# Row maxima of the second attention turned per half unit, and the scores 12 slots behind them

## The chip, the cores and the metric

One core of one Trainium2 chip runs the whole program in one launch. The metric is the device time of that launch in microseconds (us). The kernel before took 1307.47 us (median of 2 runs, 1306.88 to 1308.05).

## What is computed

Two layers on `x` of 8 sequences x 512 tokens x 128 channels, all in f32. Each layer adds to x an attention output times the SiLU of an expert network's output. Only the second layer's attention is rewritten by the change; of the first layer and of the rest of the second the order of work alone changes.

```python
xn = _layernorm(x)
s = _L0_attn_ref(xn, ...)            # windows of 10 and 20 tokens, then an FFN
g = _silu(_L0_ffn_ref(xn, ...))      # 8 experts, top 2, and one shared expert
x = x + s * g
xn = _layernorm(x)
s = _L1_attn_ref(xn, ...)            # 16 heads of 8, full softmax attention over 512 tokens
g = _silu(_L1_ffn_ref(xn, ...))      # 8 experts, top 2
x = x + s * g

# inside _L1_attn_ref
q_mag, k_mag = softplus(q), softplus(k)
q_embed = stack([q_mag * cos(qp), q_mag * sin(qp)])     # 16 numbers per head and token
k_embed = stack([k_mag * cos(kp), k_mag * sin(kp)])
scores = einsum('bhsd,bhtd->bhst', q_embed, k_embed) / D ** 0.5
attn = softmax(scores)
out = einsum('bhst,bhtd->bhsd', attn, v)
```

## The kernel before

**Orders.** No loop decides which instruction comes next on an engine. `plan0` (layer 0) and `plan1` (layer 1) write one list of named items with a slot each; every engine sorts the list by slot plus that engine's offset for the item's kind, from the hand-set tables `MOVED` and `MOVED1`, and runs its own items in that order. In `plan1` a kind with `_first` is the same item ahead of slot `BLOCKS_AT` = 158. An engine runs its list strictly in order; where an item waits for a semaphore, everything behind it on that engine waits too. That holds for SP, which issues most DMAs.

**Layer 0.** For each of 8 sequences a window attention (`window`, `qk`, `less`, `even`, `mul0`, `mul1`, `tail`), and between them 31 expert passes (`pair`, `gate`, `clip`, `silu`, `act`, `down_e`, `yev`): 8 of the shared expert on tokens in place, and 23 on tokens sorted by expert. `route` 0 to 6 works out on VectorE (and one matmul pair, `route` 4) where each token goes; then GpSimd's 64 `send` scatter the tokens to HBM, SP loads the sorted rows once all have landed, and the sorted passes begin. GpSimd also does the windows' products from the third sequence on, behind the sends.

**The second attention.** A unit is half a sequence's heads (8 heads): 16 units of 16 slots each. Scores are computed twice.
- `max`: PE (line 861) computes scores with queries on the partitions, two matmuls a slot, and VectorE (line 1758) takes the row maximum of each, one instruction a slot, into `MX`. Slot f holds the f-th such pair, 0 to 255.
- `turn` and `minus`: once a unit's 16 slots are reduced, PE transposes `MX` (line 868), ScalarE writes the negated maxima's high part to `M2`, VectorE the low part (line 1765), and SP copies both by four DMAs as rows 62, 63 and 126, 127 of the queries `QS` (`turn` in SP's part).
- `scores` and `pv`: LEAD slots behind, PE (line 899) computes the scores again, transposed, with the negated maximum added by those rows; ScalarE takes the exponential of 128x1024 into `P`; PE (line 881) multiplies by the values. There are only two PSUM banks for these scores, so a slot's matmuls wait for the exponential of the slot before.
- `oe`, `oq`, `ot`, `out`, `wo`: the output of four heads is turned, normalised, projected.

**Feeding it.** For sequence b, `embed` (slots 32b-20 on): `qk`/`qkev` (projections, and ScalarE's evictions into `EH` and `MAG`, lines 1095 and 1096), `exp` and `ln` on ScalarE, `mag` on GpSimd, `hilo` (ScalarE the high parts into `EH`, GpSimd the low parts into `MAG`). `stack(u)` is SP's copy of a unit's queries and keys from `EH` and `MAG` into slot u % 3 of `QS` and `KS`: twelve DMAs of 128 KB, four QS and four KS from `EH`, then two and two from `MAG`. It waits until `hilo` has made them, and until unit u-3 has had its last `pv`. Both units of a sequence copy from the same `EH` and `MAG`, so the first eviction of the next sequence waits on ScalarE for the stacks of both (`relu_abs`, n == 2). `max` of a unit waits for its stack; `scores` for its negated maxima (`mst`).

**Places in the orders before.** `turn(u)` and `minus(u)` at slot 16u+16; `stack(u)` of u >= 3 at 16u-9, on SP moved by +5.3 ahead of slot 158 and by -2.5 behind it; the eviction `qkev(b, 2)` at 32b-20+0.9. At slot 158 the expert blocks of layer 1 come in one piece (145 us), and after them the rest of the attention, with `get1` (8 gathers of GpSimd), `sum1` and `mix1` of each finished sequence between.

Of the kernel before, what the change touches and what calls it, by code (L numbers as in the profile page):

```python
# [118 lines left out]

MOVED1 = {'DVE': {'norm_first': -1.2, 'mix1': 2.2, 'sum_first': -3.0, 'mix_first': -3.0, 'stats_first': -1.8, 'route_first': -4.3, 'hilo_first': 4.5}, 'POOL': {'hilo_first': 3.8, 'hilo': 3.4, 'get_first': -5.1, 'mag_first': 2.9, 'send_first': 1.8}, 'ACT': {'qkev_first': 0.9, 'sum1': 2.6, 'sum_first': -2.0, 'ln': -0.7, 'vev_first': 0.9, 'ln_first': -1.5, 'exp_first': 0.3, 'route_first': -4.9, 'exp': -1.4, 'scores_first': 0.3, 'woev': 2.4, 'woev_first': 1.1, 'oe_first': 0.1, 'hilo_first': 0.1, 'outev_first': 0.3}, 'PE': {'qk_first': 0.3, 'v_first': 0.8, 'qk': 0.6, 'oq_first': 0.5, 'route_first': -4.4, 'scores_first': 0.3, 'norm_first': -0.4, 'wo': 2.3, 'out_first': 1}, 'SP': {'mix1': 1.7, 'stack': -2.5, 'stack_first': 5.3}}


# [122 lines left out]
def turns1(plan):  # L249

    uses = []
    for what, *a in plan:
# [30 lines left out]
}


def build(nc, A):
    ctx = ExitStack()
    with ctx:
# [220 lines left out]
        def _(sp):  # L509
# [479 lines left out]
        def _(act):  # L989
# [172 lines left out]
            for what, *a in plan1("ACT"):  # L1162
# [39 lines left out]
                elif what == "vev":  # L1202
                    values(*a)
                elif what == "minus":
                    u = a[0]
                    src, _ = bank_filled(act, "turn", u)
                    if u >= 2:
                        act.wait_ge(sem[f"mst{(u - 2) % 3}"], 16 * 4 * ((u - 2) // 3 + 1))
                    go("mhi", M2[32 * (u % 2):32 * (u % 2) + 8, 0, :].bitcast(F32R), src[0:8], ACT.Copy, scale=-1.0)
# [162 lines left out]
        def _(dve):  # L1372
# [328 lines left out]
            for what, *a in plan1("DVE"):  # L1701
# [48 lines left out]
                elif what == "max":  # L1750
                    u, i = a
                    s = STEPS * u + i
                    hp, t, par = i // 8, i // 2 % 4, i % 2
                    if i == 0 and u >= 2:
                        dve.wait_ge(sem["one_full"], SHARED["turn", u - 2] + 1)
                    if par:
                        dve.wait_ge(sem["ms"], s + 1)
                        go("mx", dve.tensor_reduce(MX[:, u % 2, t].rearrange("p (o h) -> p o h", o=2)[:, :, hp],  # L1758
                                                   PS[:, s % 4 - 1:s % 4 + 1, :], AX.X, ALU.max))
                elif what == "minus":  # L1760
                    u = a[0]
                    src, free = bank_filled(dve, "turn", u)
                    dve.wait_ge(sem["mhi"], u + 1)
                    m2 = M2[32 * (u % 2):32 * (u % 2) + 8]
                    dve.scalar_tensor_tensor(m2[:, 1, :].bitcast(F32R), src[0:8], -1.0, m2[:, 0, :],
                                             ALU.mult, ALU.subtract).then_inc(free, 1)
# [106 lines left out]
```

## Time and profile before

| | |
|---|---|
| runs timed | 1308.05 and 1306.88 us, median 1307.47 |
| the profiled execution | 1298.58 us, of which the span from first to last instruction is 1296.4 us |
| PE, DVE, ACT, POOL busy | 934, 846, 711, 632 us |
| layer 0 | 0 to 448 us |
| second attention ahead of the expert blocks | 448 to 893 us |
| expert blocks | 893 to 1038 us |
| second attention behind them | 1038 to 1296 us |

Times in the rows are us from the span's start, and busy means an instruction of that engine is executing. In a timeline row stand the start, the length, the engine, the line and operation, what is written and read, and how many instructions were merged; in brackets how long the engine was idle before, and on what. SPq is SP issuing DMAs: the length is that of the issues, not of the transfers.

### The profile page before, as it was taken

Reading aid. Unit: us, or ns where it says so; the run is one execution under the profiler, and the core shown is the slowest. Engines: PE = TensorE matmul, PEld = TensorE weight load, DVE = VectorE, ACT = ScalarE, POOL = GpSimd, SP = SyncE. Lnnn points to the kernel's source line nnn. Section 1 sums busy time; section 2 is a strip of 40 time slices with the busy share of each in tenths; the row PEclk is TensorE's granted clock in tenths of the full one; section 3 lists DMA queues with packets and bytes.
Section 4 is the critical chain, followed back from the end, with each engine's and each line's share of the span. In section 5 each row is a group of like instructions: output and inputs, shape, how many; then the busy total and the mean of one; then the engine's idle time right before and its main releaser. Section 6 shows DMA issues by size and latency. Waiting matters only on the chain.

```text
span 1296.4 us, 16811 instructions
## 1 busy us (share of the span) xinstructions
PE 934.2 (72%) x5540; PEld 517.4 (40%) x5540; DVE 845.9 (65%) x1327; ACT 711.1 (55%) x1056; POOL 632.0 (49%) x612
## 2 busy tenths in 40 slices
PE   5476168777777524477777777778999977778874
PEld 5233135444444312122322222226999932323221
DVE  6588176766675545877678665745666676966851
ACT  3233136555544341557865767676555556676674
POOL 6367726776774264153530657653444345606220
PEclk7767589898888865568879899978999987898999
DMA  7614245544455119224123342536777551544500
GB/s 250 244 39 124 73 107 151 128 119 122 119 128 147 60 34 117 33 48 70 29 42 49 65 91 55 108 103 130 230 216 229 161 85 44 99 59 66 75 22 12
DMA packets 90643, 132.33 MB, mean 102 GB/s; under 512 B 14909, under 2 KB 54078, under 8 KB 90558
## 3 DMA queue, kind: packets, MB, share of 16 engines
q1 hardware_dynamic: 81886, 113.69, 37.2%
q0 software_dynamic: 8192, 16.79, 5.4%
q10 hardware_dynamic: 480, 0.79, 0.5%
q8 instruction: 44, 0.72, 0.2%
q14 instruction: 41, 0.34, 0.1%
HBM read 55.71 MB, written 33.03 MB: 68 GB/s over the span
## 4 chain that ended last, share of the span: by engine, by line
PE 32%; ACT 12%; DVE 8%; issue 5%; DMA 3%; SPq 2%; POOL 2%; ACTq 0%; DVEq 0%; POOLq 0%
ACT P L991 7%; PE PS L881 6%; PE PS L924 6%; PE PS L899 6%; PE PS L943 4%; PE PS L861 3%; DMA KS<-MAG 2%; SPq L514 2%; DVE MX L1758 2%; PE PS L847 2%; PE PS L686 1%; PE PS L681 1%; ACT MAG L991 1%; PE PS L906 1%; ACT MAG L1096 1%
## 5 line engine op out<-in xcount | busy, mean ns | idle before, releaser
L1758 DVE TENSOR_REDUCE MX<-PS 128x2 f32<-128x1024 f32 x256 | 308.5, 1223 | 126.8 <-PE PS L861 120.6
L991 ACT ACTIVATE P<-PS 128x1024 f32<-128x1024 f32 x256 | 261.9, 1023 | 145.8 <-PE PS L899 141.8
L899 PE MATMUL PS<-QS,KS 64*128 64x512 f32 x512 | 133.0, 515 | 89.0 <-ACT P L991 87.0
L881 PE MATMUL PS<-P,V 128*32 128x512 f32 x1024 | 158.7, 696 | 1.3 <-ACT P L991 1.1
L861 PE MATMUL PS<-KS,QS 62*128 62x512 f32 x512 | 131.9, 514 | 34.9 <-DVE MX L1758 25.5
L899 PEld LDWEIGHTS PS<-QS,KS 64*128 64x128 f32 x512 | 53.4, 204 | 204.1 <-ACT P L991 161.5
L1321 POOL DMA_INDIRECT A<-Y1D,POS x64 | 61.8, 966 | 100.4 <-DVE A L1495 69.5
L861 PEld LDWEIGHTS PS<-KS,QS 62*128 62x128 f32 x512 | 55.1, 213 | 117.2 <-DVE MX L1758 58.1
L780 PE MATMUL PS<-XST,WB 128*128 128x512 f32 x184 | 90.7, 617 | 2.7 <-issue 2.7
L1287 POOL DMA_INDIRECT XS0D<-XN,POS x64 | 66.1, 1033 | 44.5 <-issue 44.5
L1340 POOL DMA_INDIRECT XS1D<-XN,POS x64 | 61.5, 962 | 47.1 <-DVE MX L1758 36.6
L1321 POOL DMA_INDIRECT YG<-Y0D,POS x64 | 62.7, 980 | 39.4 <-DMA Y0D<-YE 19.1
L497 POOL TENSOR_TENSOR WS<-WS,QKV 128x400 f32<-128x400 f32 (+2 forms) x54 | 64.2, 1188 | 8.2 <-DMA WS<-WD 4.0
L991 ACT ACT_TABLE_LOAD x52 | 66.7, 1283 | 1.7 <-PEq L1864 0.7
L1350 POOL TENSOR_TENSOR MAG<-MAG,EH 128x1024 f32<-128x1024 f32 x12 | 28.4, 2370 | 79.1 <-ACT MAG L991 78.5
L991 ACT ACTIVATE TH<-PS 128x512 f32<-128x512 f32 (+1 forms) x60 | 35.8, 596 | 54.5 <-PE PS L924 54.3
L476 POOL TENSOR_TENSOR G<-QKV 128x400 f32<-128x400 f32 (+2 forms) x54 | 54.5, 1036 | 20.3 <-PE PS L731 11.4
L1680 DVE SCALAR_TENSOR_TENSOR SL<-TH,PS 128x512 f32<-128x512 f32 (+1 forms) x60 | 41.0, 683 | 34.5 <-ACT TH L991 34.5
L686 PE MATMUL PS<-IDENT,XS 128*128 128x128 f32 x172 | 29.0, 294 | 39.4 <-DMA XS<-XS0D 33.7
L1519 DVE TENSOR_REDUCE WO<-WS 128x130 f32<-128x1300 f32 (+1 forms) x16 | 36.6, 2287 | 29.5 <-POOL WS L497 29.4
L1360 POOL TENSOR_TENSOR WHP<-XN,WHP 128x704 fp32r<-128x704 f32 x20 | 34.2, 1709 | 43.8 <-ACT WHP L991 43.7
L1360 POOL TENSOR_TENSOR WH<-XN,WH 128x704 fp32r<-128x704 f32 x20 | 34.1, 1705 | 43.0 <-ACT WH L991 42.9
(230 smaller groups left out, 2080.3 us busy)
## 6 DMA issues: line engine op xcount, KB each, us to landing
XN<-in_w SPq DMA_DIRECT2D x40, 352.0 KB, 3.5
WS<-WD SPq DMA_DIRECT2D x64, 200.0 KB
QS<-EH SPq DMA_DIRECT2D x64, 128.0 KB, 4.2
KS<-EH SPq DMA_DIRECT2D x60, 128.0 KB, 5.8
WB<-in_wb SPq DMA_DIRECT2D x23, 322.0 KB, 3.0
XS<-XS0D SPq DMA_DIRECT2D x23, 256.0 KB, 4.1
Y0D<-YE SPq DMA_DIRECT2D x23, 256.0 KB, 4.3
XS<-XS1D SPq DMA_DIRECT2D x20, 256.0 KB, 4.2
```

The costliest lines, as they stand in the source:

```text
L497: eng.tensor_tensor(t, t, bc(v, [128, hi - lo, k, k], 2), ALU.mult))
L780: ins = pe.matmul(PS[:, 2 * pair + m, :], w[:, at:at + 128], x, start=True, stop=True)
L861: signal(pe.matmul(PS[:, s % 4, :], QS[rows, u % 3, hp, 128 * t:128 * t + 128], KS[rows, u % 3, hp, :], start=True, stop=True), "ms")
L881: ins = pe.matmul(PS[32 * a:32 * a + 32, 6, :], V[:, u // 2 % 2, k, at:at + 32], P[:, m % 2, a, :], start=k == 0, stop=k == NT - 1)
L899: signal(pe.matmul(PS[:, 4 + s % 2, :], KS[rows, u % 3, hp, 128 * k:128 * k + 128], QS[rows, u % 3, hp, :], start=True, stop=True), "st")
L924: ins = pe.matmul(out, WHS[j % 2][:, h, w, f:f + m], x[:, j % 2, at], start=n == 0, stop=n == 2)
L991: act.activation(*a, **k).then_inc(sem[name], 1)
L1287: pool.indirect_dma_start(XS0D, bass.IndirectOffsetOnAxis(POS[0][:, k, g:g + 1], 0), XN[:, g, :], None).then_inc(sem["sent"], 16)
L1321: pool.indirect_dma_start(dst[:, k, t, :], None, src, bass.IndirectOffsetOnAxis(pos[:, k, g:g + 1], 0)).then_inc(sem[name], 16)
L1340: pool.indirect_dma_start(XS1D, bass.IndirectOffsetOnAxis(POS[1][:, k, g:g + 1], 0), XN[:, g, :], None).then_inc(sem["sent1"], 16)
L1360: go("split_lo", pool.tensor_tensor(lo, RAW[:, j % 2, h], hi.bitcast(F32), ALU.subtract))
L1758: go("mx", dve.tensor_reduce(MX[:, u % 2, t].rearrange("p (o h) -> p o h", o=2)[:, :, hp], PS[:, s % 4 - 1:s % 4 + 1, :], AX.X, ALU.max))
```

## The change

- `LEAD` 20 becomes 12: `scores`, `pv` and all that hangs on them come 8 slots sooner against `max`.
- `turn` and `minus` are done per half unit (four heads, 8 slots): 32 of each, at slots 8, 16, 24 and so on, of 4 partitions x 512. Each has four SP DMAs still, of half the size, with four semaphores in turn, and PE's `scores` wait at each half.
- `MX` is laid out so that a half unit's four columns are side by side.
- Both offset tables are set anew. Of their entries these are spoken of below. Layer 0: `route` on VectorE 0 to -5 and on PE 0 to -6. Layer 1: SP `stack_first` +5.3 to +4.6, `stack` -2.5 to 0, `minus_first` 0 to +0.3; ScalarE `qkev_first` 0.9 to 0.8, `exp_first` 0.3 to -0.6, `ln_first` -1.5 to 0, `hilo_first` 0.1 to 3.1, `ln` -0.7 to -2.9, `hilo` 0 to -0.6; GpSimd `mag_first` 2.9 to 3.9, `hilo_first` 3.8 to 5.2, `hilo` 3.4 to 0.

`get1(5)` and `get1(6)` hang on LEAD and come 8 slots sooner too.

```diff
-LEAD = 20
+LEAD = 12
...
     for u in range(UNITS):
-        put(16 * u + 16, ("turn", u), ("minus", u))
         for g in range(2):
+            put(16 * u + 8 + 8 * g, ("turn", 2 * u + g), ("minus", 2 * u + g))
             at = LEAD + 16 * u + 9 + 8 * g
...
-            def turn(u):
+            def turn(w):
+                u, g = divmod(w, 2)
                 for part in range(2):
-                    sp.wait_ge(sem[("mhi", "m2")[part]], u + 1)
+                    sp.wait_ge(sem[("mhi", "m2")[part]], w + 1)
                     for par in range(2):
                         row = 64 * par + MROW + part
-                        at = 32 * (u % 2) + 4 * par
-                        load(QS[row:row + 1, u % 3].bitcast(F32), M2[at:at + 4, part, :], f"mst{u % 3}")
+                        at = 32 * g + 2 * par
+                        load(QS[row:row + 1, u % 3, 2 * g:2 * g + 2].bitcast(F32), M2[at:at + 2, part, :], f"mst{w % 4}")
...
-            def turn(u):
-                out, full = bank("turn", u)
-                pe.wait_ge(sem["mx"], STEPS // 2 * (u + 1))
+            def turn(w):
+                u, g = divmod(w, 2)
+                out, full = bank("turn", w)
+                pe.wait_ge(sem["mx"], STEPS // 4 * (w + 1))
                 for t in range(NT):
-                    ins = pe.transpose(out[0:8, 128 * t:128 * t + 128], MX[:, u % 2, t, :], IDENT[:])
+                    ins = pe.transpose(out[0:4, 128 * t:128 * t + 128], MX[:, u % 2, t, 4 * g:4 * g + 4], IDENT[:])
...
-                if i == 0:
-                    pe.wait_ge(sem[f"mst{u % 3}"], 16 * 4 * (u // 3 + 1))
+                if i % 8 == 0:
+                    w = 2 * u + g
+                    pe.wait_ge(sem[f"mst{w % 4}"], 16 * 4 * (w // 4 + 1))
```

## Rows read from the trace of the kernel before

**Rows 1.** The page, part 4: the chain that ended last, by engine

```profile
PE 32%; ACT 12%; DVE 8%; issue 5%; DMA 3%; SPq 2%; POOL 2%; ACTq 0%; DVEq 0%; POOLq 0%
```

**Rows 2.** Stages: from:to, length, PE, PEld, DVE, ACT, POOL busy (count), clock, DMA, GB/s

```profile
1249.70:1296.40 46.70, 24.71 (x156) 8.16 (x154) 10.51 (x29) 25.16 (x28) 7.80 (x8) 0.96 0.09 24
```

**Rows 3.** Timeline, ScalarE, two slots of scores behind the last max

```profile
1267.93 1.02 ACT L991 ACTIVATE P<-PS 128x1024 f32<-128x1024 f32 x1 [0.61 <-PE PS L899]
1269.58 1.02 ACT L991 ACTIVATE P<-PS 128x1024 f32<-128x1024 f32 x1 [0.62 <-PE PS L899]
```

**Rows 4.** Timeline of layer 0: routing on VectorE, first send, first sorted rows on PE

```profile
51.29 1.55 DVE L1569 SCALAR_TENSOR_TENSOR UL<-PS,WS,H 128x512 f32<-128x512 f32 x2
...
53.42 0.42 DVE L1432 TENSOR_REDUCE RS<-RT 128x32 f32<-128x256 f32 x1
...
64.88 1.41 DVE L1569 SCALAR_TENSOR_TENSOR UL<-PS,WS,H 128x512 f32<-128x512 f32 x2
...
67.47 0.41 DVE L1478 TENSOR_TENSOR RT<-RT 128x256 f32<-128x256 f32 x1
...
70.56 1.22 POOL L1287 DMA_INDIRECT XS0D<-XN,POS  x1 [25.30 <-issue]
...
159.88 1.09 PE L686 MATMUL PS<-IDENT,XS 128*128 128x128 f32 x4 [27.57 <-DMA XS<-XS0D]
```

**Rows 5.** Stack 7: reductions until slot 104 began, SP's first and last issues, ScalarE's eviction

```profile
L1758 DVE TENSOR_REDUCE MX<-PS x105: 1212/1226/1229, 503.5 to 763.4; 128x2 f32<-128x1024 f32 x105
...
758.56 2.56 SPq L514 DMA_DIRECT2D QS<-EH  x4
...
765.11 1.66 SPq L514 DMA_DIRECT2D KS<-MAG  x2
...
773.08 0.60 ACT L1095 ACTIVATE EH<-PS 128x512 f32<-128x512 f32 x1 [0.68 <-DMA KS<-MAG]
```

**Rows 6.** Timeline: the first reduction of slot 112 and its turn's four DMAs

```profile
783.05 1.23 DVE L1758 TENSOR_REDUCE MX<-PS 128x2 f32<-128x1024 f32 x1 [1.49 <-PE PS L861]
...
784.90 2.56 SPq L514 DMA_DIRECT2D QS<-M  x4
```

**Rows 7.** The same for stacks 3 and 9: slots 40 and 136, SP, ScalarE

```profile
L1758 DVE TENSOR_REDUCE MX<-PS x41: 1212/1226/1227, 503.5 to 602.7; 128x2 f32<-128x1024 f32 x41
...
592.44 2.57 SPq L514 DMA_DIRECT2D QS<-EH  x4
...
612.62 0.60 ACT L1095 ACTIVATE EH<-PS 128x512 f32<-128x512 f32 x1
...
L1758 DVE TENSOR_REDUCE MX<-PS x137: 1212/1226/1229, 503.5 to 831.3; 128x2 f32<-128x1024 f32 x137
...
826.50 2.55 SPq L514 DMA_DIRECT2D QS<-EH  x4
...
840.46 0.60 ACT L1095 ACTIVATE EH<-PS 128x512 f32<-128x512 f32 x1
```

**Rows 8.** Stages, slots 72 to 80: routing of layer 1 beside the third embed

```profile
687.10:717.70 30.60, 22.31 (x104) 7.64 (x102) 28.41 (x68) 17.30 (x27) 0.00 (x0) 0.85 0.23 29
```

**Rows 9.** Timeline, ScalarE: the slot whose scores wait for a turn's DMAs

```profile
1254.73 1.02 ACT L991 ACTIVATE P<-PS 128x1024 f32<-128x1024 f32 x1 [0.62 <-PE PS L899]
...
1256.44 1.02 ACT L991 ACTIVATE P<-PS 128x1024 f32<-128x1024 f32 x1 [0.68 <-PE PS L899]
```

**Rows 10.** Timeline behind the blocks: evictions of sequences 6 and 7; GpSimd for sequence 7

```profile
1072.33 0.60 ACT L1095 ACTIVATE EH<-PS 128x512 f32<-128x512 f32 x1 [3.19 <-DMA KS<-MAG]
...
1149.23 0.60 ACT L1095 ACTIVATE EH<-PS 128x512 f32<-128x512 f32 x1 [1.50 <-DMA KS<-MAG]
...
1173.09 2.36 POOL L1351 TENSOR_TENSOR MAG<-MAG,TRIG 128x1024 f32<-128x1024 f32 x1
1178.56 4.57 POOL L1355 TENSOR_TENSOR MAG<-MAG,EH 128x2048 f32<-128x2048 f32 x1 [3.11 <-ACT EH L991]
1183.41 0.99 POOL L1321 DMA_INDIRECT A<-Y1D,POS  x1 [0.27 <-POOL MAG L1355]
...
1192.19 0.94 POOL L1321 DMA_INDIRECT A<-Y1D,POS  x1 [0.30 <-issue]
```

More of the change, by code:

```diff
@@ L70 @@
 BLOCKS_AT = SEND_AT + 72
-MOVED = {'POOL': {('tail', 2): 1.4, 'mul0': 0.6, ('qk', 2): 0.3, ('less', 0): 0.2, 'mul1': -1.0, ('even', 0): 0.5, ('qk', 0): 0.6, ('qk', 1): -0.5}, 'DVE': {('even', 1): 0.4, ('tail', 1): 1.0, 'yev': 0.4, ('window', 11): 0.4, ('window', 20): -0.5, 'act': 0.5, ('window', 10): -0.5, 'mul0': 1.5, ('qk', 0): 1.2, ('tail', 3): 0.3, ('less', 1): -1.0, 'mul1': -0.2, ('window', 9): -0.4, ('qk', 2): 0.3}, 'PE': {'down_e': 1.7, ('tail', 6): -1.0, ('window', 10): 0.5, ('tail', 7): -0.5, ('window', 8): 1.1, 'sorted': -1.8, ('tail', 1): -0.5, ('tail', 0): -1.0, ('window', 6): 0.7, ('pair', 0): -0.9, ('tail', 5): -0.3, ('pair', 1): 0.3}, 'ACT': {('tail', 6): -1.1, ('tail', 2): -1.1, ('window', 3): 0.8, 'sorted': -1.3, ('window', 12): 0.6, 'silu': 1.0, ('gate', 0): -0.8, ('tail', 5): -0.8, ('window', 4): 0.7, ('gate', 1): -0.1}, 'plan': {'period': 9, 'step': 3, 'start': 1}, 'SP': {('window', 14): 3.4, ('pair', 0): 2.3, 'yev': 4.5}}
+MOVED = {'POOL': {('tail', 2): 0.7, 'mul0': 1.0, ('qk', 2): 0.9, 'mul1': -1.0, ('even', 0): 0.3, ('qk', 1): -1.3, ('qk', 0): 0.3}, 'DVE': {('tail', 1): 0.8, 'yev': 0.4, ('window', 11): 0.3, ('window', 20): -0.5, 'act': 0.4, ('window', 10): -0.6, 'mul0': 1.4, ('qk', 0): 1.1, ('tail', 3): 0.5, ('less', 1): -1.6, 'mul1': -0.2, ('window', 9): -0.2, ('qk', 2): 1.3, ('even', 0): -0.1, 'route': -5}, 'PE': {'down_e': 1.3, ('window', 10): 0.7, ('tail', 7): -0.3, ('window', 8): 0.5, 'sorted': -1.9, ('tail', 1): -1.1, ('tail', 0): -0.8, ('pair', 1): 0.3, ('window', 3): -0.6, 'route': -6}, 'ACT': {('tail', 6): -1.0, ('tail', 2): -0.6, ('window', 3): 0.7, 'sorted': -1.6, ('window', 12): 0.6, 'silu': 1.5, ('gate', 0): -0.7, ('gate', 1): -0.5}, 'plan': {'period': 9, 'step': 3, 'start': 1}, 'SP': {('window', 14): 2.4, ('pair', 0): 2.3, 'yev': 4.5}}
 def plan0(engine):
@@ L120, in plan0 @@
     return out + [item for _, item in sorted(timed, key=lambda t: t[0])]
-MOVED1 = {'DVE': {'norm_first': -1.2, 'mix1': 2.2, 'sum_first': -3.0, 'mix_first': -3.0, 'stats_first': -1.8, 'route_first': -4.3, 'hilo_first': 4.5}, 'POOL': {'hilo_first': 3.8, 'hilo': 3.4, 'get_first': -5.1, 'mag_first': 2.9, 'send_first': 1.8}, 'ACT': {'qkev_first': 0.9, 'sum1': 2.6, 'sum_first': -2.0, 'ln': -0.7, 'vev_first': 0.9, 'ln_first': -1.5, 'exp_first': 0.3, 'route_first': -4.9, 'exp': -1.4, 'scores_first': 0.3, 'woev': 2.4, 'woev_first': 1.1, 'oe_first': 0.1, 'hilo_first': 0.1, 'outev_first': 0.3}, 'PE': {'qk_first': 0.3, 'v_first': 0.8, 'qk': 0.6, 'oq_first': 0.5, 'route_first': -4.4, 'scores_first': 0.3, 'norm_first': -0.4, 'wo': 2.3, 'out_first': 1}, 'SP': {'mix1': 1.7, 'stack': -2.5, 'stack_first': 5.3}}
+MOVED1 = {'DVE': {'norm_first': -1.8, 'mix1': 2.9, 'sum_first': -3.1, 'mix_first': -2.9, 'stats_first': -2.2, 'route_first': -5.0, 'hilo_first': 6.2, 'logitsev_first': -0.3}, 'POOL': {'hilo_first': 5.2, 'get_first': -1.9, 'mag_first': 3.9, 'send_first': 1.8}, 'ACT': {'qkev_first': 0.8, 'sum1': 2.2, 'sum_first': -2.2, 'ln': -2.9, 'vev_first': 0.9, 'exp_first': -0.6, 'route_first': -3.9, 'exp': -1.2, 'scores_first': 0.3, 'outev_first': 1.4, 'hilo': -0.6, 'hilo_first': 3.1, 'woev': 1}, 'PE': {'qk_first': 0.4, 'v_first': 0.9, 'oq_first': 0.7, 'route_first': -4.9, 'scores_first': 0.3, 'norm_first': -0.1, 'out_first': 1.4, 'v': 0.8, 'pv': 0.4}, 'SP': {'mix1': 3.1, 'stack_first': 4.6, 'minus_first': 0.3}}
 def plan1(engine):
@@ L281 @@
         "wide0 wide1 raw0 raw1 sent1 wd0 wd1 xs1_0 xs1_1 sto1_0 sto1_1 ygf "
-        "stk0 stk1 stk2 mst0 mst1 mst2 stored",
[1 row of a table added]
 }
@@ L396, in build @@
         P = sb1("P", [128, 2, 4, T])
-        M2 = sb1("M2", [40, 2, T])
+        M2 = sb1("M2", [36, 2, T])
         MX = sb1("MX", [128, 2, NT, 8])
@@ L1204, in _ @@
                 elif what == "minus":
[L1205 to L1209, printed above, removed]
+                    w = a[0]
+                    src, _ = bank_filled(act, "turn", w)
+                    if w >= 2:
+                        act.wait_ge(sem[f"mst{(w - 2) % 4}"], 16 * 4 * ((w - 2) // 4 + 1))
+                    go("mhi", M2[32 * (w % 2):32 * (w % 2) + 4, 0, :].bitcast(F32R), src[0:4], ACT.Copy, scale=-1.0)
                 elif what in ("exp", "ln"):
@@ L1753, in _ @@
                     hp, t, par = i // 8, i // 2 % 4, i % 2
-                    if i == 0 and u >= 2:
-                        dve.wait_ge(sem["one_full"], SHARED["turn", u - 2] + 1)
+                    if i % 16 == 0 and u >= 2:
+                        dve.wait_ge(sem["one_full"], SHARED["turn", 2 * (u - 2) + i // 16] + 1)
                     if par:
                         dve.wait_ge(sem["ms"], s + 1)
-                        go("mx", dve.tensor_reduce(MX[:, u % 2, t].rearrange("p (o h) -> p o h", o=2)[:, :, hp],
-                                                   PS[:, s % 4 - 1:s % 4 + 1, :], AX.X, ALU.max))
+                        tops = MX[:, u % 2, t, 4 * (hp // 2):4 * (hp // 2) + 4].rearrange("p (o h) -> p o h", o=2)
+                        go("mx", dve.tensor_reduce(tops[:, :, hp % 2], PS[:, s % 4 - 1:s % 4 + 1, :], AX.X, ALU.max))
                 elif what == "minus":
[L1761 to L1765, printed above, removed]
+                    w = a[0]
+                    src, free = bank_filled(dve, "turn", w)
+                    dve.wait_ge(sem["mhi"], w + 1)
+                    m2 = M2[32 * (w % 2):32 * (w % 2) + 4]
+                    dve.scalar_tensor_tensor(m2[:, 1, :].bitcast(F32R), src[0:4], -1.0, m2[:, 0, :],
                                              ALU.mult, ALU.subtract).then_inc(free, 1)
-                    dve.wait_ge(free, SHARED["turn", u] + 1)
+                    dve.wait_ge(free, SHARED["turn", w] + 1)
                     dve.sem_inc(sem["m2"], 1)
```

1 row of the table SIGNALS is left out of this document.

## The prediction

> **What bounds the kernel now.** I read the chain of waits first. PE holds the largest share and no engine much more than a third [rows 1], so the time is made of hand-overs between engines, and a step is worth what it does to the hand-over that ends last in its stage. Next came the second attention behind its last row maximum, 46.7 us [rows 2], where only the scores loop runs. There two exponentials start 1.65 us apart, 1.02 us of it ScalarE at work, the rest ScalarE waiting for PE [rows 3]. The loop is serial: exponential, bank free, two matmuls, next exponential. Nothing fills its gaps, and it is the floor of every slot: a slot with row maxima as well takes 1.65 us too where nothing else is in the way. So the second attention costs 256 loops of 1.65 us, plus every stall put into ScalarE's or PE's order, plus the slots in which only maxima run. The third view is layer 0, where PE stands still for 27.6 us until the first sorted rows land [rows 4]. The fourth is SP: which of its items waits in front of which [rows 5 to 7].
>
> I write T(f) for the start of the first reduction of slot f: T(104) = 763.4, as 104 reductions began ahead of it [rows 5].
>
> **The change part by part.**
>
> *Lead 20 to 12.* 8 slots of scores move from behind the last maximum to slots 12 to 20. At the end they save 8 x 1.65 = 13.2 us [rows 3]. At the start they join slots that VectorE and the first embed pace; between nothing and 8 exponentials of 1.02 us is added [rows 3]. I take 3, as these slots are slower than 1.65 us and mostly have the room. Together -10.2.
>
> *Routing of layer 0.* With VectorE's parts moved by -5 slots and PE's by -6, all seven parts stand ahead of the first pass. Before, pass work stood among them from 51.29 to 53.42 and from 64.88 to 67.47 us, 2.1 + 2.6 = 4.7 us ahead of the positions [rows 4]. The first send (70.56) comes 4.7 us sooner. The sends run back to back, and PE then waits 27.6 us for the rows behind them; the displaced pass work fits into that wait, so the whole shift arrives at 159.88 [rows 4]: -4.7. If that cover were gone, the pass work would take the 4.7 us back.
>
> *SP's order: the part that decides.* The turns come twice as often, and SP runs them in line with the stacks. Take stack 7, the second unit of sequence 3. Before, the turns next to it are at 96 and 112 (16u+16) and it stands between, so it goes as soon as unit 4 has its last product: at 758.56 us. Its last issue ends at 766.77, the transfers land by 773.08, 14.5 us after the start, and ScalarE's first eviction of sequence 4 waits exactly for them [rows 5]. After, its place is 16u - 9 + 4.6 = 107.6, and the turn of half unit 12 stands in front at 104.3. SP waits there for VectorE's low part of the maxima, which needs slot 103 reduced. In the trace a turn's four issues end at 784.90 + 2.56 = 787.46, 4.4 us after its slot's reduction began (783.05) [rows 6]. So stack 7 starts at T(104) + 4.4 = 767.8, 9.2 us later, although its buffer is free 8 slots sooner than before. The eviction keeps its place (32b - 20 + 0.8 against 0.9). ScalarE runs in order: behind it stand the next exponentials, PE's scores wait for those, PE's maxima stand behind its scores, and VectorE waits for the maxima. The stall is the loop's: 9.2 us.
>
> The same holds for sequences 2, 3 and 5. For stack 9 the start goes from 826.50 to 831.3 + 4.4, 9.2 us later; the eviction at 840.46 came 14.0 us after its start and had no slack. For stack 3 it goes from 592.44 to 602.7 + 4.4, 14.7 us later, of which 5.7 us were slack (612.62 - 592.44 = 20.2 against 14.5): 9.0 [rows 7]. Stack 5 is of the same size. Full price 4 x 9.1 = 36 us. In sequence 3 VectorE is busy for 28.4 of 30.6 us with the routing of layer 1 [rows 8], and can work on while ScalarE stands; I take 3 us there and 8 in each of the others, for the little that can catch up: +27 (bounds 0, if something else ends last there, and 36).
>
> Here a page of the Trainium skill would make it less. By "DMA: Bandwidth & Descriptors" (Anatomy of one DMA) a DMA from GpSimd costs about 2.0 us plus bytes over 436 GB/s; as an estimate for SP's last transfer of 128 KB that is 2.3 us after its issue, so a stack would take 8.2 + 2.3 = 10.5 us, each stall would be 4 us shorter and the total 12 us less. The trace has 14.5 us for the same thing, so I go by the trace.
>
> *Sixteen more turns.* Each adds four transposes, a ScalarE copy, a VectorE instruction and four small DMAs. Where the loop runs freely, the slot that waits for a turn takes 1.71 us instead of 1.65 [rows 9]: 16 x 0.06 = 1 us. The other bound is a VectorE place of 1.23 us lost at each [rows 6]: 20. Most slots are paced by the loop; I take +4.
>
> *High and low parts of the embed ahead of the blocks.* ScalarE's `hilo` moves by 3 slots, 5 us [rows 3], and with it the low parts that the first stack of a sequence waits for. Before, they just came in time. Three such stacks (4, 6, 8): 0 to 15 us, taken +3, because GpSimd's work for them ends later than the old place of `hilo` anyway.
>
> *Behind the blocks.* Stacks 11 and 13 now stand ahead of the turn, and their buffers come free sooner: the eviction waits of 3.2 and 1.5 us go [rows 10]. Against it, for sequence 7 the gathers of `get1(5)` now stand between GpSimd's `mag` (ends 1175.45) and the low parts: 9.7 us (1183.41 to 1193.13) make the low parts end at 1189.7, not 1183.1 [rows 10], less 2 slots by the earlier `ln`. The two cancel: 0 (-5 to +10).
>
> *The other offsets* swap neighbours in layer 0's steady part; no row prices them: 0, bounded by the 4.7 us of the routing either way.
>
> The sum: -13.2 + 3 - 4.7 + 27 + 4 + 3 = +19.1. Against the profiled execution, 1298.6 + 19.1 = 1317.7 us. The timed runs' median stands 8.9 us above that execution, so I forecast 1326.6 us.
>
> **The rivals.**
>
> *No stall at the eviction (ends on the fast side).* If ScalarE does not wait there, because PE's or VectorE's own work ends last around the embeds, the 27 go: 1298.6 - 7.9 = 1290.7, timed 1299.6. For it speaks sequence 3's busy VectorE [rows 8]; against it, that before the change the eviction of sequence 4 began the moment the stack landed [rows 5]. It decides from the point where the landing comes ahead of what else the eviction needs.
>
> *A turn caught behind a stack (slower by over 2%).* Behind the blocks stack 14 stands at 215, ahead of half unit 26's turn at 216, and waits for the low parts of sequence 7. If these end at 1189.7 [rows 10], SP issues the stack's last four (2.5 us) and only then the turn's four (2.56 us [rows 6]), some 6 slots late, with 4 to spare between turn and scores. Price about 6 x 1.65 = 10 us on top: 1336.6. It decides from the point where the low parts end after slot 218 or so; the earlier `ln` speaks against it.
>
> *The shorter transfer.* By the page named above the stack would land 4 us sooner, a mechanism of this kernel's eviction: 1326.6 - 12 = 1314.6. The measured 14.5 us [rows 5] speak against it.
>
> **Chances and range.** The forecast 0.53 (own range 1312 to 1342, by 0 to 36 on the stalls scaled to most of it and 1 to 20 on the turns), no stall 0.24, caught turn 0.17, shorter transfer 0.06. About 2% is what a measurement of this kernel tells from no change: 1281.3 to 1333.6. Of the forecast a fifth lies above, and most of the caught turn; of no stall a tenth lies below, if the free places behind the blocks pay as well. So faster 0.03, same 0.71, slower 0.26. The range reaches from the lower half of no stall, 1292, to 1344.
>
> **What would show it.** In the changed kernel: the exponentials behind the last reduction 12, not 20, and the last stage about 13 us shorter; the first send near 66 us and PE's first sorted rows near 155; stacks 3, 5, 7 and 9 starting right behind a turn's four DMAs, and ScalarE idle for 6 to 9 us ahead of the first eviction of sequences 2, 4 and 5 with KS<-MAG as releaser; no such wait in sequences 6 and 7; low parts of sequence 7 behind eight gathers. It is wrong if those waits are short, if the pace between them is faster than before by as much, or if the steady part of layer 0 moved by more than 5 us.

## The result, and the profile after

The changed kernel took 1359.05 us (median of two runs, 1356.83 to 1361.27), 1.0404 times the kernel before (95% interval 1.036 to 1.0448): 4% slower, where 1.5% was forecast. Its profiled execution took 1361.27 us, 62.7 us above the one profiled before; the medians are 51.6 us apart, so terms read from the two traces come out a little large.

The chain that ended last, by engine, in the changed kernel (page, part 4):

```profile
PE 30%; ACT 11%; DVE 6%; DMA 6%; issue 6%; SPq 5%; POOL 3%; ACTq 0%; DVEq 0%; POOLq 0%
```

Against [rows 1] PE, ScalarE and VectorE lose share, while DMA goes from 3% to 6% and SP's issues from 2% to 5%. The chain that ended last now runs more through transfers and SP's order.

The end of the second attention gained as forecast: the stage behind the last row maximum (from:to, length, PE, PEld, DVE, ACT, POOL busy, clock, DMA share, GB/s), to be held against [rows 2],

```profile
1326.20:1359.50 33.30, 16.08 (x102) 5.68 (x102) 5.89 (x17) 14.85 (x17) 1.28 (x2) 0.89 0.05 13
```

and two exponentials in it, the second waiting for a turn (timeline, ScalarE):

```profile
1330.90 1.02 ACT L994 ACTIVATE P<-PS 128x1024 f32<-128x1024 f32 x1 [0.62 <-PE PS L902]
1332.61 1.02 ACT L994 ACTIVATE P<-PS 128x1024 f32<-128x1024 f32 x1 [0.69 <-PE PS L902]
```

33.3 us in place of 46.7, and a free slot that waits for a turn takes 1.71 us [rows 3, 9].

Layer 0, to [rows 4]: GpSimd's first send and PE's first sorted rows (timeline).

```profile
67.45 1.22 POOL L1290 DMA_INDIRECT XS0D<-XN,POS  x1 [21.53 <-issue]
...
157.41 1.09 PE L687 MATMUL PS<-IDENT,XS 128*128 128x128 f32 x4 [4.39 <-DMA XS<-XS0D]
```

Both come some 3 us sooner.

Where the time went shows in windows cut at the row maxima. Slots 40 to 48, 72 to 80, 104 to 112, 136 to 144, then 88 to 104, 120 to 136, 152 to 160 and 8 to 24, in the kernel before:

```profile
602.70:623.00 20.30, 16.82 (x88) 6.39 (x88) 14.85 (x25) 17.08 (x24) 9.13 (x11) 1.00 0.22 41
687.10:717.70 30.60, 22.31 (x104) 7.64 (x102) 28.41 (x68) 17.30 (x27) 0.00 (x0) 0.85 0.23 29
763.40:783.10 19.70, 15.22 (x76) 4.92 (x76) 10.38 (x11) 12.97 (x18) 8.59 (x9) 1.00 0.51 81
831.30:850.80 19.50, 15.05 (x76) 4.92 (x76) 10.36 (x10) 13.06 (x18) 8.63 (x9) 1.00 0.48 83
735.50:763.40 27.90, 22.64 (x152) 8.43 (x148) 21.24 (x22) 18.32 (x22) 19.08 (x18) 1.00 0.59 106
803.40:831.30 27.90, 22.66 (x152) 8.43 (x148) 21.21 (x21) 18.28 (x22) 20.60 (x18) 1.00 0.57 109
874.30:1042.90 168.60, 162.99 (x1360) 154.59 (x1358) 105.72 (x150) 96.86 (x153) 68.29 (x42) 0.98 0.66 189
521.00:560.00 39.00, 20.32 (x68) 8.12 (x68) 32.13 (x45) 20.31 (x27) 9.95 (x12) 0.56 0.33 50
```

and the same slots in the changed kernel:

```profile
604.60:639.40 34.80, 22.44 (x92) 7.88 (x90) 16.89 (x34) 19.41 (x28) 7.75 (x9) 0.70 0.44 60
705.20:742.50 37.30, 25.79 (x93) 9.14 (x94) 29.07 (x68) 16.37 (x25) 0.00 (x0) 0.68 0.32 43
796.20:825.60 29.40, 17.59 (x80) 5.66 (x79) 10.93 (x11) 13.57 (x18) 8.62 (x9) 0.83 0.45 72
879.80:912.50 32.70, 20.88 (x80) 6.39 (x78) 10.93 (x11) 14.47 (x20) 8.62 (x9) 0.74 0.41 67
760.80:796.20 35.40, 24.61 (x145) 8.42 (x146) 21.96 (x22) 19.55 (x23) 24.02 (x21) 0.90 0.44 81
845.40:879.80 34.40, 25.04 (x145) 8.54 (x146) 21.96 (x22) 19.55 (x23) 23.28 (x21) 0.90 0.46 84
931.50:1107.60 176.10, 162.64 (x1352) 154.64 (x1352) 106.42 (x151) 97.99 (x154) 72.84 (x42) 0.96 0.64 185
515.20:559.60 44.40, 30.99 (x124) 10.94 (x124) 33.53 (x49) 29.64 (x36) 10.78 (x14) 0.65 0.24 33
```

The four embed stretches lost 14.5 + 6.7 + 9.7 + 13.2 = 44 us, the two that hold the starts of units 6 and 8 lost 7.5 + 6.5 = 14, the entry to the blocks 7.5, slots 8 to 24 at the start 5.4. The other stretches together lost some 12, of which 184 to 192 (17.2 to 20.2 us) and 216 to 224 (14.8 to 19.2) hold 7.4. In the embed stretches the granted clock fell as well.

Stack 7 in the changed kernel: the reductions until slot 104 began (instructions grouped by tile), then from the timeline SP and ScalarE's first eviction of sequence 4.

```profile
L1762 DVE TENSOR_REDUCE MX<-PS x105: 1214/1225/1226, 497.2 to 796.2; 128x2 f32<-128x1024 f32 x105
```

```profile
797.43 2.36 SPq L514 DMA_DIRECT2D QS<-M  x4
799.89 2.55 SPq L514 DMA_DIRECT2D QS<-EH  x4
...
814.27 0.60 ACT L1098 ACTIVATE EH<-PS 128x512 f32<-128x512 f32 x1 [9.03 <-DMA KS<-MAG]
```

The stack starts right behind the turn's DMAs, 3.7 us after slot 104 began (4.4 forecast from [rows 6]), and the eviction comes 14.4 us after that. ScalarE stood for 9.03 us. In sequences 2, 3 and 5 it stood for 9.96, 6.84 and 9.05 us with the same releaser.

Stack 6 also stands behind a turn, that of half unit 10, whose last issue ended at 764.56 (timeline, SP, then PE's first maxima of unit 6):

```profile
765.04 2.57 SPq L514 DMA_DIRECT2D QS<-EH  x4
...
779.51 0.80 PE L862 MATMUL PS<-KS,QS 62*128 62x512 f32 x2 [3.88 <-DMA KS<-MAG]
```

In the kernel before, unit 6's first maxima did not wait for their stack.

The entry to the blocks: SP's turn, stack 10 and sorted rows, then PE's first sorted rows.

```profile
932.85 2.46 SPq L514 DMA_DIRECT2D QS<-M  x4
935.70 2.57 SPq L514 DMA_DIRECT2D QS<-EH  x4
...
943.46 11.73 SPq L514 DMA_DIRECT2D XS<-XS1D  x4
...
950.95 1.09 PE L687 MATMUL PS<-IDENT,XS 128*128 128x128 f32 x4 [6.08 <-DMA XS<-XS1D]
```

The rows' load stands behind stack 10, and that behind a turn; PE idles 6.08 us. The prediction does not mention this wait.

Turn 22, behind stack 12 (timeline, SP and PE's first scores that need it), and then turn 31, issued 45 us after the last stack (SP and PE's weight load for the scores that wait for it):

```profile
1172.79 2.42 SPq L514 DMA_DIRECT2D KS<-MAG  x2
...
1175.26 2.51 SPq L514 DMA_DIRECT2D QS<-M  x4
...
1182.64 0.80 PE L902 MATMUL PS<-QS,KS 64*128 64x512 f32 x2 [4.20 <-DMA QS<-M]
...
1327.61 2.36 SPq L514 DMA_DIRECT2D QS<-M  x4
...
1332.04 0.21 PEld L902 LDWEIGHTS PS<-QS,KS 64*128 64x128 f32 x2 [1.12 <-DMA QS<-M]
```

The free turn is in use 2.1 us after its last issue ended (1329.97), the caught one 4.9 us after (1177.77). The slot of scores that waits for turn 22 took 6.41 us from exponential to exponential, 1.71 where a turn is free. Turn 28, whose first issue came 2.7 us after the last of stack 15 had ended, was in use 2.1 us after its own last issue as well. Turn 26, issued 5.2 us after its slot began because stack 14 stood in front of it, made another of 5.98 us.

### The profile page after: what moved, and what is told of

Read it like the earlier page. It is cut to its first block, busy times and chain, and to the rows that moved or that the text cites. A ratio compares the mean times of both kernels' runs of the same rounds, so it can differ in the third digit from the quotient of the medians.

```text
span 1359.5 us, 17128 instructions
## 1 busy us (share of the span) xinstructions
PE 968.5 (71%) x5604; PEld 532.8 (39%) x5604; DVE 843.2 (62%) x1343; ACT 718.6 (53%) x1072; POOL 633.5 (47%) x612
## 4 chain that ended last, share of the span: by engine, by line
PE 30%; ACT 11%; DVE 6%; DMA 6%; issue 6%; SPq 5%; POOL 3%; ACTq 0%; DVEq 0%; POOLq 0%
PE PS L927 6%; PE PS L883 5%; SPq L514 5%; ACT P L994 5%; PE PS L902 4%; PE PS L946 4%; DMA KS<-MAG 3%; PE PS L862 3%; PE PS L848 2%; DVE MX L1762 2%; ACT MAG L994 1%; PE PS L870 1%; PE PS L909 1%; POOL A L1324 1%; PE PS L687 1%
## 5 line engine op out<-in xcount | busy, mean ns | idle before, releaser
L781 PE MATMUL PS<-XST,WB 128*128 128x512 f32 x184 | 95.3, 644 | 0.0
L848 PE MATMUL PS<-XNT,WATT 128*128 128x512 f32 x64 | 51.1, 899 | 30.9 <-ACT MAG L1099 28.1
L1572 DVE SCALAR_TENSOR_TENSOR UL<-PS,WB,H 128x512 f32<-128x512 f32 x46 | 33.7, 748 | 47.1 <-ACT H L994 38.6
L732 PE MATMUL PS<-G,HEADSUM 128*32 128x400 f32 x176 | 24.7, 599 | 41.5 <-POOL G L476 23.1
```

What stands on the lines that cost most here:

```text
L781: ins = pe.matmul(PS[:, 2 * pair + m, :], w[:, at:at + 128], x, start=True, stop=True)
L848: signal(pe.matmul(out, WATT[:, n, :], XNT[:, b], start=True, stop=True), full)
```

## The experiments

Ratios are against the kernel before, run on the same chip (its medians there were 1305.8 to 1306.8 us); differences in us are between medians, or between stretches of two profiled executions. In the cuts of code, `...` stands for lines left out.

**The odd stacks ahead of the turn.**

```diff
-        put(16 * u - 9, ("stack", u))
+        put(16 * u - (18 if u % 2 and u < 11 else 9), ("stack", u))
```

> The changed kernel with one edit: the stacks of units 3, 5, 7, 9 stand 9 slots earlier on SP, ahead of the half unit's turn that they now wait behind. Theory A (the stall at the first eviction of sequences 2 to 5, and what follows from it, is the loss): the four stretches from slot 32b-24 to 32b-16 lost 14.5 + 6.8 + 9.7 + 13.2 = 44 us against the kernel before; with the stacks early the 7 to 10 us idle times of ScalarE at KS<-MAG go, and the time is 35 to 45 us below 1359, so 1314 to 1324. Theory B (the new order of the slots around the embed is itself slower, the stall only takes the place of other waits): under 15 us, so above 1344.

1327.44 us, ratio 1.0159 (1.011 to 1.0208): 31.6 us back. The stretches 40 to 48 and 104 to 112 take 21.8 and 19.6 us. Theory A holds, though 3 us short of the 35 to 45 that it forecast.

**PE kept busy in the stall.** Ahead of the second scores item of units 2, 4, 6 and 8, in the first run 20, 14, 19 and 19 times, in the second 38, 28, 36 and 36:

```diff
+AGAIN = {2: 20, 4: 14, 6: 19, 8: 19}
...
+                    for _ in range(AGAIN.get(u, 0) if (i, a) == (1, 2) else 0):
+                        pe.matmul(PS[:, 4 + s % 2, :], KS[rows, u % 3, hp, 128 * k:128 * k + 128], QS[rows, u % 3, hp, :],
+                                  start=True, stop=True)
```

> The changed kernel with the stall left in, but PE repeats one scores matmul 20, 14, 19, 19 times while ScalarE waits for the stack (same result in the same bank). Theory A2 (the stall costs twice: PE, idle for 9 us, runs at a lower granted clock afterwards, two projection matmuls take 2.07 us instead of 1.12): ScalarE's idle time at KS<-MAG stays 7 to 10 us, the granted clock of the embed stretches rises from 0.68 to 0.83 to over 0.9, and the time is 10 to 18 us below 1359, so 1341 to 1349. Theory B2 (only the wait itself costs): within 4 us of 1359.

> As the run with PE busy in the stall, but 38, 28, 36, 36 repeats, as eighteen of them took 4.4 us there and the stall is 7 to 10 us: PE then works through the whole stall. Theory A2 (the idle time lowers the granted clock, and that is part of the loss): the first projection matmuls behind the stall take 1.12 us each and not 2.07, the stretches 40 to 48 and 136 to 144 come down from 34.8 and 32.7 us to under 30, and the time is 10 to 18 us below 1359, so 1341 to 1349. Theory B2 (PE's clock there costs nothing, as something else ends last): within 4 us of 1359.

1361.89 (1.0439, 1.0405 to 1.0472) and 1365.95 us (1.0448, 1.0415 to 1.0482): no gain. In the first, 18 repeats took 4.4 us, PE stood idle again for 1.5 us and its next projections took 2.07 us, as those ahead of the stall did in that execution. In the second the clock does what theory A2 says. In the changed kernel, four windows around the stall, and then from the timeline PE's projections on either side of it:

```profile
612.00:616.00 4.00, 2.99 (x17) 0.86 (x14) 2.91 (x3) 2.05 (x2) 0.94 (x1) 1.00 1.10 128
620.00:624.00 4.00, 0.00 (x0) 0.00 (x0) 0.00 (x0) 0.00 (x0) 0.00 (x0) 0.50 0.82 99
628.00:632.00 4.00, 3.19 (x6) 0.89 (x6) 1.23 (x1) 2.86 (x5) 0.00 (x0) 0.50 0.00 0
640.00:644.00 4.00, 3.77 (x24) 1.50 (x24) 2.66 (x4) 3.34 (x4) 1.35 (x3) 1.00 0.01 3
```

```profile
613.66 1.13 PE L848 MATMUL PS<-XNT,WATT 128*128 128x512 f32 x2
...
625.89 2.07 PE L848 MATMUL PS<-XNT,WATT 128*128 128x512 f32 x2 [9.26 <-ACT MAG L1099]
```

In the second run slots 40 to 48 and 48 to 56, then 104 to 112 and 112 to 120:

```profile
600.00:630.50 30.50, 25.71 (x130) 13.50 (x128) 16.87 (x35) 18.85 (x27) 6.69 (x7) 1.00 0.46 68
630.50:655.50 25.00, 21.64 (x104) 10.03 (x104) 14.36 (x25) 17.35 (x24) 16.32 (x14) 0.73 0.04 10
799.30:827.20 27.90, 23.94 (x116) 11.67 (x114) 10.93 (x11) 13.31 (x18) 8.61 (x9) 1.00 0.47 76
827.20:848.20 21.00, 15.62 (x92) 6.63 (x92) 11.04 (x12) 16.18 (x20) 12.85 (x8) 0.92 0.05 17
```

With PE busy the clock stays at 1.00 through the stretch, which comes down from 34.8 to 30.5 and from 29.4 to 27.9 us; in the next one it is lower than in the changed kernel, and 3.6 and 1.2 us go back. In sequence 5 the pair is 5.0 down and 2.1 up. So the lower clock behind the stall is real, and worth 0.7 + 0.3 + 2.9, some 4 us in three sequences, not the 10 to 18 of theory A2. In sequences 2 and 5 the lower clock of the next stretch is there without repeats too: the run with the odd stacks early, which has neither them nor the stall, takes 25.0 us at 0.73 and 20.9 at 0.92. In sequence 3 the repeats stood behind a matmul of the routing, began only when the stall was over and added 11 us of their own, which the total holds.

**Half-unit turns alone, lead 20.** The kernel before with its own tables, the changed kernel's turns, and odd stacks early. In the second run the even stacks are cut in two, the eight DMAs of high parts ahead of turn 2u-2 and the four of low parts behind it:

```diff
+            put(16 * u - 9, ("stkhi", u))
+            put(16 * u - 7, ("stklo", u))
```

> The kernel before with turns per half unit alone: lead 20 and both order tables as before, the stacks of units 3, 5, 7, 9 placed 9 slots earlier so that they stand ahead of a turn. Theory A: sixteen more turns cost what the prediction took, +4 us (1 to 8), so 1308 to 1316, as no eviction waits longer. Theory B (a turn in the middle of a unit breaks the pace wherever it stands): +15 to +25 us, so 1322 to 1332.

> The kernel before with turns per half unit alone (lead 20, old tables, odd stacks early), and the even stacks cut in two around the turn. Theory D (all that the half turns cost is the stacks that wait behind them on SP): 1338 comes down to 1308 to 1316, that is +1 to +9 us for sixteen more turns. Theory E (each further turn costs PE, ScalarE and VectorE their places, about 1.5 us each): 1326 to 1334.

1338.17 (1.0254, 1.0223 to 1.0285) and 1321.68 us (1.0122, 1.0075 to 1.0169). The first lies above both expectations, 31 us over the kernel before; the second between them. Slots 88 to 104 and the entry to the blocks, uncut and then cut (two kernels, two fences):

```profile
742.70:776.60 33.90, 25.25 (x157) 9.43 (x158) 22.05 (x22) 18.77 (x23) 18.44 (x18) 0.95 0.48 97
896.90:1080.50 183.60, 164.46 (x1364) 155.97 (x1364) 106.56 (x152) 97.40 (x154) 69.83 (x42) 0.94 0.64 189
```

```profile
745.70:774.70 29.00, 23.59 (x158) 9.13 (x159) 21.94 (x23) 18.73 (x23) 18.47 (x18) 1.00 0.52 101
886.70:1064.90 178.20, 164.46 (x1364) 154.99 (x1364) 106.43 (x151) 97.28 (x154) 69.78 (x42) 0.96 0.66 192
```

The starts of units 6 and 8 are nearly back at 27.9 us, and PE's wait for unit 6's stack, 3.48 us uncut, is gone. What remains of the 15.6 us above the kernel before is mostly the entry to the blocks, 178.2 against 168.6, where the rows still stand behind the low parts of stack 10: 9.6 us. That leaves about 6 for sixteen more turns and whatever else differs; it is a remainder and was not isolated.

**Embed offsets of the kernel before, without and with the cut**, both on top of the early odd stacks (lead 12).

Of `MOVED1`, the entries that differ alone:

```diff
-  'DVE': 'hilo_first': 6.2;  'ACT': 'exp_first': -0.6, 'hilo_first': 3.1;  'POOL': 'hilo_first': 5.2, 'mag_first': 3.9
+  'DVE': 'hilo_first': 4.5;  'ACT': 'exp_first': 0.3, 'ln_first': -1.5, 'hilo_first': 0.1;  'POOL': 'hilo_first': 3.8, 'mag_first': 2.9
```

> The run with the odd stacks early, and in it the offsets of exp, ln, hilo and mag ahead of the blocks as in the kernel before (hilo on ScalarE 3.1 to 0.1), so that the high parts are there 3 slots sooner. Theory C (stacks 6, 8 and 10 are late because hilo was moved): the stretches 88 to 96, 120 to 128 and 152 to 160 give back 5 to 6 us each, so 1310 to 1313. Theory D (they are late because a half unit's turn stands in front of them on SP, hilo is only matched to it): within 5 us of 1327.

> The run before, and the stacks of even units cut in two on SP: the eight DMAs of high parts ahead of the turn of the half unit, the four of low parts behind it. Theory D: the turn no longer stands in front, stretches 88 to 96, 120 to 128 and 152 to 160 come down to 14, 14 and 169 us as in the kernel before, and the turns of half units 22 and 26 no longer land behind all twelve transfers of a stack (6 us each down to 2): 1327 - 20 - 8 = 1299 (1295 to 1306). Theory C: no better than the run with the old offsets alone.

1339.89 (1.0271, 1.0241 to 1.0302) and 1332.36 us (1.0191, 1.0159 to 1.0224). Both theories missed. The old offsets alone made it slower, and unit 6's first maxima still waited 4.51 us for their stack, as the turn stands in front of it. With the cut the turns of half units 10, 14 and 18 were late in place of the stacks: their slots of scores took 2.88, 3.74 and 10.08 us. At 10 and 14, eight transfers of a stack went ahead of the turn, which has four slots with lead 12. At 18 more stood in front: SP waited with the high parts of stack 10 until 906.29, and eight weight loads of the blocks behind them (912.89 to 920.99) held the turn until 921.03. The slots that wait for turns 22 and 26 went down to 2.03 and 1.95 us as expected.

**Layer 0's table alone**, in the kernel before (`MOVED` of the changed kernel, nothing else).

> The kernel before with the new offsets of layer 0 alone. Theory A (the routing stands ahead of the first passes, and that is all): -5 to -7 us, so 1300 to 1303; the first send near 66 us, PE's first sorted rows near 154. Theory B (the gain is lost again, as the steady part or the start of layer 1 is paced by something else): within 2 us of 1307.

1297.17 us, ratio 0.9923 (0.9898 to 0.9948): 9.6 us faster, twice what the routing was to give. In its trace PE's first sorted rows come 2.7 us sooner than before (157.15), and layer 1's first instruction on VectorE 8.7 us sooner (439.98 in place of 448.67). This is the one version that beats both kernels.

**Rows ahead of stack 10, then stacks 12 and 14 cut around the turn.**

```diff
-        put(BLOCKS_AT - 1, ("rows", j))
+        put(BLOCKS_AT - 5, ("rows", j))
...
+        if u in (12, 14):
+            put(16 * u - 9, ("stkhi", u))
+            put(16 * u - 7, ("stklo", u))
```

> The run with the odd stacks early, and the first two loads of sorted rows (rows 0 and 1 of the expert blocks) put 4 slots earlier on SP, ahead of stack 10. Theory D (at the entry to the blocks PE waits 6.1 us for rows whose load stands behind stack 10, which stands behind a half unit's turn): the wait goes, the stretch 152 to 160 comes from 176 to 170 us, and the time from 1327 to 1319 to 1323. Theory F (the blocks are paced by the weights, the rows only seem to end last): within 3 us of 1327.

> The run before, and stacks 12 and 14 cut in two on SP, the turn of half unit 22 or 26 between the high and the low parts. Theory D (these turns were issued in time but landed behind all twelve transfers of the stack): the slots of scores that took 7.5 and 5.7 us go down to about 2, and the time by another 7 to 9 us, so 1311 to 1316 if the rows gave 6. Theory G (unit 12 or 14 then starts late, as its low parts land later): within 3 us of the run before.

1319.56 (1.0126, 1.0074 to 1.0177) and 1311.12 us (1.0061, 1.0021 to 1.01), from 1327.44. The intervals of neighbours overlap, so the stage decides: slots 152 to 160 went from 176.2 us to 169.0 with PE's first rows at no wait for the DMA, and the two caught slots of scores from 6.48 and 5.78 us to 2.00 and 1.71 (1.71 and 1.71 in the run with three parts below, which has the same cut). Turn 22 with the cut (SP; then PE):

```profile
1135.74 2.50 SPq L518 DMA_DIRECT2D QS<-M  x4
...
1138.79 1.28 SPq L518 DMA_DIRECT2D QS<-MAG  x2
...
1140.60 0.50 PE L910 MATMUL PS<-QS,KS 64*128 64x512 f32 x2
```

**Turns on ScalarE's DMA queue**, on top of that and with the old embed offsets: two DMAs behind `minus`, two a slot later, none on SP.

> The run before with the embed offsets of the kernel before (hilo 3 slots sooner), and all turns issued by ScalarE on its own DMA queue, two DMAs after each of two exponentials, no turn on SP. Theory D (everything that the half turns cost is the queue that they share with the stacks): stretches 88 to 96 and 120 to 128 go down from 19.5 to 14 us, and the time to 1290 to 1303, below the kernel before. Theory H (a DMA issue costs ScalarE about 0.65 us of its own order, as for the keys of unit 0, and the loop has no room for it): 128 x 0.65 = 83 us less what the loop hides, 1320 to 1380.

1353.1 us, ratio 1.0375 (1.0332 to 1.0417), within theory H's range and 42 us above the run that it builds on. The old embed offsets changed with it, and by themselves they made the run with the odd stacks early 12 us slower, so not all of the 42 is the queue's. Slots 232 to 248, which no stack disturbs, take 32.9 us, 27.9 in the changed kernel. Nor did the other queue keep a turn clear of a stack (SP's stack 6, ScalarE's turn 10, PE):

```profile
759.57 1.17 ACTq L1219 DMA_DIRECT2D QS<-M  x2
...
760.33 1.71 SPq L519 DMA_DIRECT2D KS<-MAG  x2
...
766.45 0.50 PE L900 MATMUL PS<-QS,KS 64*128 64x512 f32 x2 [3.40 <-DMA QS<-M]
```

The turn's last issue ended at 760.74, and PE could start 5.7 us later, not 2.1.

**Lead 20 in place of 12**, with the early odd stacks (`LEAD = 20`, nothing else).

> The run with the odd stacks early (half turns, new tables) with lead 20 in place of 12: the lead by itself. The prediction's step: the shorter lead is worth 13.2 us at the end and costs 3 at the start, so lead 20 is 10 us slower: 1337. Theory I (the shorter lead costs nearly what it brings, as the first exponentials slow slots 8 to 16 by 7 us and turns 22 and 26 are caught for another 8): lead 20 gives the same time within 4 us, 1323 to 1331.

1327.55 us, ratio 1.0172 (1.0131 to 1.0213), against 1.0159 with lead 12: theory I. The step of the prediction that this run tests, 10 us slower, did not come. By stage, lead 20 costs 14.6 us behind the last maximum (33.2 to 47.8) and gives back 4.3 in slots 8 to 24, 4.2 in 160 to 168 and 4.3 in 216 to 224. The lead as such is worth nothing here.

**Stacks 4, 6 and 8 in three parts**, with rows ahead, late stacks cut and the old embed offsets: the four QS<-EH (`stkhq`) ahead of the turn, KS<-EH (`stkhk`) and the low parts behind it. Then the same with lead 16.

```diff
+            put(16 * u - 9, ("stkhq", u))
+            put(16 * u - 8, ("stkhk", u))
+            put(16 * u - 7, ("stklo", u))
```

> The run with rows ahead and late stacks split, the embed offsets of the kernel before, and on SP stacks 4, 6 and 8 in three parts: the four QS<-EH ahead of the half unit's turn, KS<-EH and the low parts behind it. Theory D (what is left of the loss are stacks 6 and 8, late because hilo was moved behind the turn; with eight DMAs ahead of the turn it is the turn that lands late, with four neither is late): stretches 88 to 104 and 120 to 136 go from 35.3 and 36.6 us to 29 to 31, no slot of scores there over 2.1 us, and 1311 comes down to 1297 to 1304. Theory J (with four slots between turn and scores there is no room for a stack's transfers at all): 1307 to 1315, with a slot of scores that waits 3 us or more for QS<-M in units 5 and 7.

> The run before with lead 16: eight slots between a turn and its scores, not four. Theory D: nothing was late any more, and four more slots of scores behind the last reduction cost 4 x 1.65 = 6.6 us, less some 3 in slots 8 to 16: 2 to 7 us slower than the run before. Theory J: the room is what was missing, 3 to 10 us faster than the run before.

1315.41 (1.0062, 1.0042 to 1.0082) and 1309.57 us (1.004, 1.0015 to 1.0065). Locally the first did what theory D says. Slots 88 to 104 and, between them and 120 to 136, slots 112 to 120:

```profile
753.00:781.90 28.90, 22.14 (x145) 7.78 (x146) 21.87 (x22) 17.81 (x21) 17.83 (x18) 1.00 0.69 123
802.90:826.90 24.00, 16.86 (x92) 7.57 (x92) 11.03 (x11) 18.27 (x22) 18.22 (x11) 0.86 0.11 32
826.90:856.00 29.10, 22.12 (x145) 7.79 (x146) 21.87 (x23) 17.82 (x21) 17.84 (x18) 1.00 0.70 122
```

35.3 and 36.7 us became 28.9 and 29.1, no slot of scores there waited, and unit 6's first maxima waited 0.72 us for their stack. But slots 112 to 120 rose from 19.8 to 24.0, 80 to 88 from 18.2 to 22.6 and 144 to 152 from 20.9 to 23.7, and the total stayed. The old offsets cost this: with them alone the same slots rose to 23.7, 22.5 and 23.8. What ends last in those slots was not isolated. This profiled execution (1325.13 us) also lost 9.3 us behind the last maximum: 42.5 us at a granted clock of 0.51, where the run with rows ahead took 33.2 at 0.89. Lead 16 came out 5.8 us lower, within theory J's 3 to 10, but the intervals overlap; theory D's 2 to 7 us slower did not come.

## Why the prediction was wrong, point by point

It forecast 1326.6 us; 1359.05 came. The mechanism that carried the sum, a stack waiting on SP behind a half unit's turn, is there at every place named. It was priced at four places and acts at more. The failing step is "SP's order: the part that decides", which went through the odd stacks alone, and with it the terms that should have held the rest: the starts of units 6 and 8 at 14 us and not 3, the entry to the blocks at 8 and turns 22 and 26 at 8.4 where the sum has nothing. These are 27 of the 32 us missed.

- **Eviction stalls, +27:** 31.6 by the experiment. The waits sum to 9.96 + 6.84 + 9.03 + 9.05 = 34.9 us, near the full price of 36. The discount for sequence 3 was wrong: VectorE's busy routing did not hide the stall, it cost 6.84, not 3.
- **Entry to the blocks, not in the sum:** 7 to 8 us. Stack 10 stands between turn 18 and the rows. The prediction followed SP's order through the embeds only, and not on to what stands behind the last stack.
- **High and low parts, +3:** 14 us in the trace at units 6 and 8. The prediction looked for the cause in the later `hilo` alone. What decides is the half unit's turn in front of the stack: unit 6's first maxima wait 3.88 us for it, still 4.51 with `hilo` back in its old place, and 0.72 once the stack is cut around the turn as well. That cut brought the two stretches back to 28.9 and 29.1 us, but its gain went into their neighbours, so no run gave these 14 us back in the total.
- **Behind the blocks, 0:** the evictions of sequences 6 and 7 did lose their waits [rows 10] (0.1 and 0.5 us in place of 3.2 and 1.5), and GpSimd's low parts of sequence 7 did stand behind eight gathers. The rival of the caught turn came true at stack 14, where the slot took 5.98 us in place of 1.71, 4.3 of the 10 priced, and at stack 12, which it did not name, with 6.41, 4.7 more than a free slot; undoing both gave 8.4.
- **Lead, -13.2 + 3:** -13.4 at the end, as forecast. At the start 5.4 between the two traces and 4.3 by the lead alone, not 3. With lead 20 giving the same time, the four slots between turn and scores also pay for the caught turns, a cost that the prediction kept apart from the lead.
- **Layer 0, -4.7:** -9.6. The first send came 3.1 us sooner than in [rows 4], at 67.45 where 66 was forecast, and PE's first sorted rows 2.5 us sooner, at 157.41 and not 155, with 4.39 us of waiting left. So the routing gave less than taken; the rest of the 9.6 came behind the first sorted rows, where the other offsets, priced at 0 (4.7 either way), act. Which of them is not shown.
- **Sixteen more turns, +4:** about 6, as a remainder.

The sum of what was measured, 31.6 + 8 + 14 + 8.4 + 5.4 + 6 - 13.4 - 9.6 = 50.4, stands against 51.6. That it comes so close is partly luck: 14 and 5.4 are read from two traces that lie 11 us further apart than the medians, 6 is a remainder, and each term is uncertain by some us. What edits gave back in the total is 31.6 + 7.9 + 8.4 = 48 us, from 1359.05 to 1311.12.

Of the other rivals, no stall at the eviction is refuted by the releaser of each wait, and the shorter transfer too. The Trainium skill, "DMA: Bandwidth & Descriptors" (Anatomy of one DMA), with a fit for DMAs issued by GpSimd, would have a stack land 10.5 us after its start as an estimate. The trace has 14.4 us after the change and 14.5 before it [rows 5], so the trace decides. The chance of 0.26 for slower by over 2% was too small: the bounds of the single terms (36, 15, 10) were kept, but as if no two could come true together, while all have one cause, a turn on SP where a stack wants to go.

## What to carry to other kernels

When an item becomes more frequent in an in-order queue, list every other item of that queue with what now stands in front of it, and behind that, and price each; do not stop at the one that decides. A shorter distance between producer and consumer also takes away the room for large transfers in between, so its gain has to be set against every one of them. Undo a cause in the place where it is seen and look at the stretches next to it: here what an edit won in one stretch was twice lost in the next, in part or whole.

## What was not expected of the hardware

- A small transfer waits for large ones issued ahead of it: 4.9 us from last issue to use behind a stack (turn 22), 2.1 without (turn 31). The Trainium skill, "DMA: Bandwidth & Descriptors" (Queues, rings and completion order), has each DMA engine take a queue's descriptors in the order of its ring, and the completion come after the engine's earlier writes; the trace agrees with these two numbers.
- A second queue did not help: 5.7 us on ScalarE's queue beside SP's stack. The same page of the Trainium skill (Issuing engines are not separate DMA queues) says that other issuing engines save the issue time alone; the run agrees.
- PE stood idle for 9.26 us in the stall of sequence 2 (616.6 to 625.9). The granted clock was 0.50, the lower of the two levels (1.2 and 2.4 GHz), already in the window 620 to 624, and stayed there until some 13 us after PE had resumed, with projections of 2.07 us in place of 1.13. Keeping PE busy through the stall kept it at 1.00 there.
- The stage behind the last maximum, with the same 102 matmuls and 17 ScalarE instructions, took 33.2 us at a granted clock of 0.89 (rows ahead) and 42.5 at 0.51 (three parts). What set the clock there is not shown.
